# A two-layer attention and expert kernel: turning the row maxima in step 3 of 8 instead of step 6, with all hardware loops written out

## The diff under test

In each attention stage the maxima of the next stage are turned at the end of step index 2 (it was 5), copied in step index 3 (it was 6), and the previous outputs are copied one head later, turned at the end of step index 4 (it was 3) and scaled one step later. The last values of the previous stage run after the second head of step index 1 instead of at the end of step index 0, and the first values of the stage in step index 2 instead of at the end of step index 1. Every hardware loop, on all engines, becomes a loop of the program's text, so its body is written out with constant counts and addresses. The sums computed are the same.

```diff
@@ sync engine, stores of the parts @@
-            with sp.Fori(0, FIRST_STORES) as b:
+            for b in range(0, FIRST_STORES):
                 store_parts(b)
...
@@ ScalarE, attention @@
                             act.activation(probs[:, step % PSLOTS, h, :], psum[:, S_BANK + n % S_RING, :],
                                            ACT.Exp).then_inc(exp_done, 1)
-                            if h == 1 and s == 1 and b * Z + z >= 1:
+                            if h == 2 and s == 1 and b * Z + z >= 1:
                                 copy_out(b * Z + z - 1)
-                            if h == 1 and s == 6 and (z + 1 < Z or not last):
+                            if h == 1 and s == 3 and (z + 1 < Z or not last):
                                 copy_max(b, z + 1)
...
@@ TensorE, first layer's projections @@
-            with pe.Fori(0, B) as b:
+            for b in range(0, B):
                 for i in range(2):
...
@@ TensorE, attention @@
                             if ahead:
                                 max_block(b, y, n, False)
-                            if h == 1 and s != 1 and step >= 2:
+                            if h == 1 and s == 2:
+                                values(step - 2, 0)
+                            if h == 1 and step >= 2:
                                 values(step - 2, 1)
-                        if step:
+                        if step and s != 1:
                             values(step - 1, 0)
-                        if step and s == 0:
-                            values(step - 1, 1)
-                        if (z, s) == (4, 3):
+                        if (z, s) == (4, 2):
                             pe.wait_ge(ranks_copied[0], b + 1)
-                        if s == 5 and (z + 1 < Z or not last):
-                            if b * Z + z:
-                                pe.wait_ge(norm_done, b * Z + z)
+                        if s == 2 and (z + 1 < Z or not last):
+                            if b * Z + z > 1:
+                                pe.wait_ge(norm_done, b * Z + z - 1)
                             turn_max(b, z + 1)
                         if (z, s) == (3, 7):
-                            pe.wait_ge(nm_copied, b * Z + z + 2)
+                            pe.wait_ge(norm_done, b * Z + z)
                             rank(0, b, AUX_BANK)
-                        if b * Z + z and s == 3:
-                            turn_out(b * Z + z - 1, b * Z + z + 1)
+                        if b * Z + z and s == 4:
+                            turn_out(b * Z + z - 1, min(b * Z + z + 2, B * Z))
...
@@ VectorE, attention @@
-                        if b * Z + z and j == 4 * GH + 1:
+                        if b * Z + z and j == 5 * GH + 1:
                             normalise(b * Z + z - 1)
...
@@ TensorE, second layer's experts @@
-            with pe.Fori(0, B - 1) as b:
+            for b in range(0, B - 1):
                 layer1(b, False)
             layer1(B - 1, True)
```

More of the change, by code:

```diff
@@ L380, in _ @@
             load_unit(0, 0)
-            with sp.Fori(FIRST_STORES, B) as b:
+            for b in range(FIRST_STORES, B):
                 store_parts(b)
@@ L520, in _ @@
             pool.wait_ge(consts, 7)
-            with pool.Fori(0, B) as b:
+            for b in range(0, B):
                 link = chain(split_link[1], b * SPLIT_LINKS)
@@ L661, in _ @@
             deviation(0, 0)
-            with act.Fori(0, B - 1) as b:
+            for b in range(0, B - 1):
                 batch(b, False)
@@ L810, in _ @@
             experts0(0, True, False, None)
-            with act.Fori(1, BESIDE) as i:
+            for i in range(1, BESIDE):
                 experts0(i, False, False, None)
@@ L1185, in _ @@
             experts0(0, True, False, None)
-            with pe.Fori(1, BESIDE) as i:
+            for i in range(1, BESIDE):
                 experts0(i, False, False, None)
@@ L1390, in _ @@
             normalised(0)
-            with dve.Fori(0, B - 1) as b:
+            for b in range(0, B - 1):
                 batch(b, False)
@@ L1598, in _ @@
             experts0(0, True, None)
-            with dve.Fori(1, BESIDE) as i:
+            for i in range(1, BESIDE):
                 experts0(i, False, None)
@@ L1611, in _ @@
             layer1(0, True, False)
-            with dve.Fori(1, B - 1) as b:
+            for b in range(1, B - 1):
                 layer1(b, False, False)
```

## What the kernel has to compute

```python
xn = layernorm(x)
q, k, v = (linear(xn, W, b).reshape(4, 1024, 16, 8) for W, b in (q, k, v))
scores = einsum('bqhd,bkhd->bhqk', q * 8 ** -0.5, k)
out = einsum('bhqk,bkhd->bqhd', softmax(scores), v).reshape(4, 1024, 128)
x = x + out @ Wo.T + bo + experts0(xn)      # silu-gated, dense 128 -> 2 x 128 -> 128
xn = layernorm(x)
x = x + attention1(xn) + experts1(xn)       # attention over the head's 8 dimensions; gelu, 128 -> 512 -> 128
```

## Baseline

| | |
|---|---|
| time, median of 3 | 1367.81 us |
| profiled execution: its own time, span | 1366.12 us, 1364.4 us |
| TensorE, VectorE, ScalarE, GpSimd busy | 86%, 65%, 62%, 26% of the span |
| mean granted TensorE clock | 0.944 |
| VectorE's maxima reduces (L1400) | 512 of 1223 ns, 613.3 us |
| ScalarE's exps (L692) | 1024 of 596 ns, 556.1 us |
| TensorE's scores (L959), maxima blocks (L898), values (L925) | 365.0, 367.8 and 318.4 us |

### One profiled run, no edit

The page is one execution under the profiler, slowest core; times in us unless marked ns, Lnnn a source line. Parts: engine busy times, 40 slices in busy tenths (PEclk is TensorE's granted clock), DMA queues, the critical chain, the costliest instruction groups (busy, mean ns, idle before and its releaser), DMA issues.

```text
span 1364.4 us, 27629 instructions
## 1 busy us (share of the span) xinstructions
PE 1178.1 (86%) x9393; PEld 554.7 (41%) x9394; DVE 893.3 (65%) x1574; ACT 846.6 (62%) x1532; POOL 350.0 (26%) x628
## 2 busy tenths in 40 slices
PE   3787898989898989898989899889889999899990
PEld 2521222222222222222222221678867677677770
DVE  4777999989999889898989940254454253454111
ACT  2513777878777777777878785335646456356440
POOL 4420010310301212103012140040624547613404
PEclk9865999999999999999999996999989999899995
DMA  9330000100100001001000120353311322312312
GB/s 314 133 121 27 9 18 26 37 18 13 42 26 18 25 25 41 24 4 41 26 3 16 56 95 24 86 139 109 113 44 57 88 58 75 87 49 67 94 32 69
DMA packets 84844, 80.13 MB, mean 59 GB/s; under 512 B 10590, under 2 KB 70294, under 8 KB 84729
## 3 DMA queue, kind: packets, MB, share of 16 engines
q1 hardware_dynamic: 75004, 61.42, 14.9%
q0 software_dynamic: 8192, 16.79, 4.2%
q10 hardware_dynamic: 1536, 0.43, 0.2%
HBM read 42.53 MB, written 35.69 MB: 57 GB/s over the span
## 4 chain that ended last, share of the span: by engine, by line
PE 49%; ACT 17%; DVE 10%; issue 9%; DMA 5%; SPq 5%; POOL 3%; DVEq 1%; ACTq 0%; POOLq 0%
ACT probs L692 12%; PE psum L959 11%; PE psum L925 10%; DVE mpart L1400 6%; PE psum L1113 5%; PE psum L1091 5%; SPq L396 4%; DMA ring<-nmT 3%; PE psum L1104 3%; PE psum L1010 2%; PE psum L1146 2%; POOL v_all L571 2%; PE psum L938 1%; PE psum L1164 1%; ACT oT L680 1%
## 5 line engine op out<-in xcount | busy, mean ns | idle before, releaser
L692 ACT ACTIVATE probs<-psum 128x512 f32<-128x512 f32 x1024 | 556.1, 596 | 164.5 <-PE psum L959 162.0
L1400 DVE TENSOR_REDUCE mpart<-psum 128x2 f32<-128x1024 f32 x512 | 613.3, 1223 | 64.9 <-PE psum L898 55.5
L959 PE MATMUL psum<-ring 51*128 51x512 bf16 x1024 | 365.0, 393 | 65.5 <-DMA ring<-nmT 26.7
L898 PE MATMUL psum<-ring 51*128 51x512 bf16 x1024 | 367.8, 402 | 11.6 <-DVE mpart L1400 8.4
L925 PE MATMUL psum<-probs,v_all 128*9 128x256 f32 x4096 | 318.4, 389 | 5.9 <-ACT oT L680 5.9
L959 PEld LDWEIGHTS psum<-ring 51*128 51x128 bf16 x1024 | 85.5, 93 | 372.3 <-ACT probs L692 315.1
L504 POOL TENSOR_TENSOR pool_pause<-ident 128x1 f32<-128x1 f32 x172 | 35.2, 204 | 644.1 <-DVE mx L1407 590.1
L707 ACT ACTIVATE probs<-psum 128x512 f32<-128x512 f32 x168 | 98.3, 596 | 144.5 <-PE psum L1104 87.6
L571 POOL DMA_INDIRECT v_all<-outs_dram,row_of x128 | 126.8, 991 | 193.8 <-DMA outs_dram<-probs 150.3
L925 PEld LDWEIGHTS psum<-probs,v_all 128*9 128x9 f32 x4096 | 65.4, 89 | 153.4 <-issue 145.1
L1113 PE MATMUL psum<-ring,probs 128*128 x768 | 109.6, 284 | 2.8 <-DVE probs L1567 2.8
(11 more groups left out here) (205 smaller groups left out, 1034.6 us busy)
## 6 DMA issues: line engine op xcount, KB each, us to landing
probs<-rows_dram SPq DMA_DIRECT2D x48, 256.0 KB, 3.1
outs_dram<-probs SPq DMA_DIRECT2D x48, 256.0 KB, 2.4
rows_dram<-ring SPq DMA_DIRECT2D x12, 512.0 KB, 7.6
qk_parts_dram<-attn SPq DMA_DIRECT2D x8, 768.0 KB, 3.6
ring<-qk_parts_dram SPq DMA_DIRECT2D x64, 96.0 KB
ring<-qk_parts_dram SPq DMA_DIRECT2D x64, 64.0 KB
x_sb<-_attn_hidden_states_dram SPq DMA_DIRECT2D x4, 512.0 KB, 7.2
ring<-qk_parts_dram SPq DMA_DIRECT2D x64, 32.0 KB
```

The source lines that it names most:

```text
L692: act.activation(probs[:, step % PSLOTS, h, :], psum[:, S_BANK + n % S_RING, :], ACT.Exp).then_inc(exp_done, 1)
L898: pe.matmul(psum[:, A_BANK + j % A_RING, :], ring[rows, g, 0, h % HH, q0:q0 + P], ring[rows, g, 1, h % HH, kh * BANK:(kh + 1) * BANK], sta ...
L959: pe.matmul(psum[:, S_BANK + n % S_RING, :], ring[rows, g, 1, h % HH, s * P:(s + 1) * P], ring[rows, g, 0, h % HH, half * QH:(half + 1) * ...
L1400: dve.tensor_reduce(mpart[:, y % 2, kh, h:h + A_READ, qt], psum[:, bank:bank + A_READ, :], AX.X, ALU.max).then_inc(amax_done, 1)
```

## Timing with the edit

New time over old: 0.9707, so faster.

The changed kernel takes 1327.11 us (median of 4 runs, 1324.45 to 1328.80) against 1367.69 us before (median of 4): ratio 0.9707, 95% interval 0.9683 to 0.9732, or 40.6 us less. The profiled execution has a span of 1325.9 us at a mean granted clock of 0.943, against 1364.4 us at 0.944. So the clock as a whole does not explain it.

A forecast was written before the change was run, and what follows sets the result against it. VectorE's reduces were taken as the attention's floor, with at most about 64 us removable. From 1368 us, 28 net for the attention and 12 for the loops came off, giving 1328 us, range 1304 to 1350.

The forecast's parts named there:

- The stage boundary: Attention, start of each stage: turning the maxima three steps sooner removes about 0.95 us of waiting per stage, 29 us in all.
- The values spread over three steps: Attention, steps 0 to 2 of a stage: spreading the values may give another 0.2 us per stage, 6 us.
- VectorE as the next limit: Attention: some of the gain returns as VectorE becomes the limit; 7 us taken off, leaving a net attention gain of 28 us.
- The projections' loop: TensorE's projection loop: three waits with no releaser, 7.1 us; writing out the loops was counted to save about that.
- The loops of the experts and of layer 1: Experts and the three looped batches of layer 1: writing out their loops saves an estimated 5 us.
- The rival: Late maxima from VectorE block TensorE over 1 us per stage, longer code loads late in layer 1: about 1376 us; slower, chance 0.05.

## Looking back

### Why the prediction was right in sum, and which terms were off

**The stage boundary (forecast: 0.95 us a stage, 29 us over 31 stages, less 7 us given back to VectorE).** Right. This is the main cause of the measured outcome: the maxima of the next stage were copied so late that four DMA issues of 0.75 us each and their landing ended behind the stage's end. Turned three steps earlier, the last issue ends almost 9 us before the next stage's first exp, TensorE's wait for the stored maxima fell from 41.2 us in 32 waits to 4.9 us in one, and ScalarE's idle time ahead of a stage's first exp fell from 1.24 to 0.33 us in the stage compared. With the early turn of the maxima alone, and all loops kept, the attention up to the 31st stage took 655.9 us, with the whole change 652.7, before 678.2. The last step of a stage, which ends with this wait, got 0.84 us shorter. The net gain forecast for the attention was 28 us; from first to last exp the traces show 26.8 us (728.7 to 701.9).

**The values spread over three steps (forecast: 0.2 us a stage).** Right in size, if small: alone it took a stage from 22.51 to 22.33 us; on top of the early maxima it gave 0.10 us. Most of it only moves: 0.65 us leaves the first two steps and 0.57 us comes into the third.

**VectorE as the next limit (forecast: 7 us returned).** The net gain fits, its reason is not shown. Of a stage of 21.3 us VectorE is now busy for 19.5 to 20.2 us, but TensorE for 19.8 to 19.9 us, so the two are equally near the limit; VectorE still waits 36.6 us for maxima blocks in all, 55.5 before. The boundary's 0.84 us and the values' 0.1 to 0.18 us sum to about 1.0 us a stage, and 0.85 us were measured, so some 5 us came back over 31 stages. With the early maxima alone the first step of a stage took 3.13 us instead of 2.97.

**The projections' loop (forecast: 7 us).** Wrong, and this is the step that failed. Three waits of TensorE without a releaser, 7.1 us at the transposes that open each turn of the projection loop, were taken as time on the path. With the loop written out they fell to 2.3 us, but the first exp came at 122.2 us, before at 122.1. TensorE waited for VectorE and ScalarE instead; the last batch's values projection starts at 76.09 us in both traces. TensorE was not the engine that set the pace there. With the loops alone written out, and the attention as before, the first exp came 0.9 us sooner (all loops but layer 1's) or 2.2 us sooner (all loops), never 7.

**The loops of the experts and of layer 1 (forecast, as an estimate: 5 us).** Too small by a factor of three. With layer 1's three loops alone written out, the kernel took 1351.2 us against 1365.7, and the three batch intervals went from 79.3, 88.4 and 94.5 us to 77.6, 84.2 and 84.1. The trace of the kernel before held the largest part: VectorE's first instruction after its one back edge came 5.17 us late with no releaser, 4.76 us of it directly behind the branch. TensorE sat idle for 6.64 us ahead of the transposes that need this instruction's output, and they took 1.97 us, in the written-out form 1.06, as the granted clock had fallen. Five us of waiting became ten us of interval: TensorE was idle for 9.8 us of it instead of 4.9, and the rest was clock (mean 0.95 instead of 1.00). The 5.9 us of the first two intervals were not traced to a cause. The Trainium skill ("Advanced Engine Details and Errata", ISA Cache) says that instructions are cached in lines of 16 KB and few of them. The trace agrees on the size for one of its two instruction queues: 70 packets carried 1.15 MB before, 84 carried 1.38 MB after, 16.4 KB each. The other queue moves 8 KB at a time (42 packets, 0.34 MB before). The rule would make a loop whose body is longer than the cache load again at the back edge. The traces are in line with that for this wait: in the four kernels that wait 4.7 to 4.8 us there (the one before and three that change only the attention), a packet of 8 KB starts 2.9 us behind the branch, and in the kernel that waits 0.29 us (the loops outside layer 1 written out) there is none. That the load is what holds VectorE, and why it lasts so long, is argued and not shown; other transfers kept the 16 DMA engines at 80% or more at that moment. It does not happen at every loop: from 1083 to 1276 us in the kernel before, with TensorE's loop over layer 1 turning until 1266 us, the 16 KB queue carried no packet at all.

**The rival (late maxima would block the earlier turn, late code would slow layer 1: 1376 us).** It did not happen. GpSimd ended the maxima 2.4 us before their turn in the stage compared. The written-out layer 1 loads more code (14 more packets of 16 KB in the whole program), but no wait without a releaser in its chain lasts as long as the loop's did: the longest is 1.14 us instead of 4.76.

So 28 + 7 + 5 became 26.8 + 0 + 16, less 4.8 us behind the attention, mostly expert matmuls at a clock of 0.50. Forecast 1328 us, measured 1327.1: the mechanism of the attention was right, but the sum is nearer than its terms deserve. Two errors in the loops and one loss of clock cancelled, and that is luck.

**What stays open.** With only the loops outside layer 1 written out the kernel took 1344.6 us, 21 less than before, though the stretches of these loops gained about 1.2 us. Some 8 us came from the clock of the last attention stages, 3 us from the attention ahead of them, and 9 us from layer 1, whose loops were not touched; 7 of the 9 lie in the interval with VectorE's back edge. Whether the place of the code against the loaded blocks makes the back edge cheap or dear was not tried, nor what lets the clock fall in the last attention stages of one program and not of another. This also means that parts of this change measured alone differ by several us for reasons outside of the parts; the stretches of the traces are the firmer evidence.

### What to carry to other kernels

When an operand goes through a chain of small steps to memory (turn, copy, four issues, landing), place the chain by its length, here 4.4 us from the copy on, and by when its input is ready, not just ahead of its use; the check is the idle time of the first instruction of a stage against that of the others. For loops, look at the first instruction of each engine after a back edge: here 5.17 us of idle time without a releaser on the engine that TensorE waited for were worth ten, since the clock fell with them, while 7.1 us on an engine that waits for others anyway were worth next to nothing. Small changes of one part are compared by stretches of the trace, as the clock in an untouched stage can move the total by as much as the part itself.

### What the runs showed of the hardware

In the last two attention stages (scores, exps and values, no maxima blocks) the kernel before and the one with only the loops outside layer 1 written out run the same instructions, yet took 50.5 and 42.5 us. What differs is the granted clock: at 0.50, that is 1.2 GHz, for some 23 us of them, or at 1.00, 2.4 GHz, throughout. With the early maxima alone they took 61.1 us, with the clock at 0.50 for some 55 us. In the kernel before the clock fell at 828 us. In the 5 us of the first row below TensorE was busy for 4.06 us at full clock; the kernel with the other loops written out had 4.08 and 4.17 and kept its clock (windows view of each):

```profile
820.00:825.00 5.00, 4.06 (x39) 1.06 (x39) 0.00 (x0) 3.49 (x7) 1.92 (x2) 1.00 0.12 41
825.00:830.00 5.00, 4.17 (x24) 0.79 (x23) 0.00 (x0) 3.69 (x8) 0.00 (x0) 0.82 0.02 3
830.00:835.00 5.00, 5.00 (x29) 0.63 (x28) 0.00 (x0) 3.20 (x6) 0.00 (x0) 0.50 0.00 0
```

```profile
815.00:820.00 5.00, 4.08 (x32) 0.93 (x31) 0.00 (x0) 3.58 (x8) 2.87 (x3) 1.00 0.17 55
820.00:825.00 5.00, 4.17 (x39) 1.09 (x38) 0.00 (x0) 4.04 (x9) 0.00 (x0) 1.00 0.01 3
```

Once at half clock TensorE was busy in all of the 22 us from 830 to 852 us, and got the clock back only at 852.1 us, when the last exp of the attention had started. The Trainium skill ("TensorE: Matmul & The Clock Gate", What's actually happening) says that the lower clock is the default and that activity releases it; here TensorE was busy by the profile, whose matmul ends are modelled, and stayed at 0.50 for 24 us, with the early maxima alone for 58 us. The measurement differs from the sentence in that, and nothing in these runs tells the reason.

The end of a hardware loop's turn cost its engine at most 0.3 us behind the branch at all back edges of the kernel before but one, and 4.76 us at that one (VectorE, layer 1), with an 8 KB instruction packet inside the wait.
